# Masked attention with loads, statistics and token maxima taken tile by tile, quantizing without centring, and first steps moved across the seams

## Chip, cores and metric

One core of one Trainium2 chip runs the whole kernel in one launch. The metric is the device time in microseconds (us), as the median of three runs.

## What is computed

`x` is 4 batches of 512 tokens of 512 numbers, `ctx` 4 x 512 x 128. Two layers follow each other, with a residual after every part:

```python
x = x + masked_attention(q=ctx, k=ctx, score=layernorm(x))   # softmax((qp @ kp.T) * scale * score, masked)
x = x + quantized_gated_ffn(layernorm(x))                    # 1408 wide
x = x + latent_attention(layernorm(x), ctx)                  # 16 heads
x = x + routed_experts(layernorm(x))                         # 32 experts of rank 16, the best 2 of each token
```

The quantized part rounds to 8-bit floats (e4m3, largest value 448), each token and each row of the weights by its own largest magnitude:

```python
scale = max(abs(x)) / (448 * 6);  xr = (x / scale)[:, idx]
scale_x = max(abs(xr), axis=1) / 448;  qx = fp8(xr / scale_x)
Wr = W[:, idx];  w_scale = max(abs(Wr), axis=1) / 448;  qw = fp8(Wr / w_scale)
y = qx * scale_x @ (qw * w_scale).T * scale
...
t = silu(g) * u        # g, u: two such products, their columns in the order of down_idx
```

The attention's softmax is added to the token rows themselves: after it each token's sum has grown by one. A token's mean after the first part is therefore its mean before plus 1/512.

## The kernel before, in words

The work runs as five stages one after the other, each a block of five engine programs that wait for each other by semaphores; all engines meet at a block's end (lines 91, 342, 732 and 1074 stand for these ends in the trace). A tile is 128 tokens: 16 tiles, four to a batch. A block's end waits for the last instruction of every engine, and tiles of SBUF that outlive a stage (`x_res`, `tok`, the weights) are allotted outside it.

**Masked attention** (`stage_masked_attention`, from line 88). SyncE loads weights, biases, the whole context, and then x batch by batch, with the masks after the first batch. VectorE takes the statistics of all 16 tiles first (`statistics`, line 294), then for each tile a product of scores and normalized tokens into `a_z` (line 317), a sum with the masks that also gives the row's minimum (line 320), and the previous tile's residual update (line 308), which also accumulates the token's new sum. ScalarE converts both masks whole (lines 259, 260), copies queries and keys, and for each tile normalizes (line 268), takes the exponential (line 249) and, five tiles late (`SQUARE_LAG`), the sum of squares about the new mean (line 274). Its result rows go to `a_unread`, and only the accumulated sum is used. POOL makes `rstd` and `shift` of each batch, then issues 22 gathers of weight rows (11 of the gate's, 11 of the up projection's, by `down_idx`) and the new means of a batch (line 187) once that batch's tiles are updated.

**Quantizing** (`stage_quantize`). 50 items in the order 22 weight tiles, 16 token tiles, 12 pieces of the down weights. For each item ScalarE scales it twice, as a magnitude (line 539) and as a value (line 540), VectorE shifts (line 692) and rounds (line 697), TensorE transposes (line 629) and ScalarE keeps the result (line 551), two items later; four slots lie between. Token items are read from the tokens minus their mean, which POOL writes into `w_raw` (line 521) over the weight rows that are done. VectorE reduces the weights' maxima in four groups (`TOPS`, line 645), the centred tokens' maxima in two (line 656), and the down weights' (line 650). The products of the latent attention's 16 heads are put between the items (`heads`); SyncE loads a head's weights when the products two heads back are done. The last five tiles' squares are here too (line 545).

**Gated feed-forward** (`stage_quantized_gated`). For each tile the gate product (line 866, `g_psg`), the up product (`g_psu`), Silu, the product, again rounding and the down product; POOL adds the residual (line 816), SyncE stores the tokens and waits at the end of the stage for the stores to land.

**Latent attention** (`stage_latent_attention`). 32 units of a batch and two heads in a hardware loop, with the first experts' preparation in the tail of the last batch (`in_tail`, `expert_weights`, `expert_tokens`, by slot numbers `j`). At the start ScalarE converts the rotary key weights (line 1634), then copies the first x tiles.

**Experts** (`stage_routed_experts`). Eight pairs of tiles. For the first pair TensorE does `hidden(0)`, then the pair's scores, `hidden(1)` and only then the transposition of the scores. VectorE meanwhile waits for the gate vectors (`attr`, `wa`), multiplies and sums them (line 2010), takes statistics, and then chooses the experts.

## Time and profile before

| | us |
|---|---|
| median of three runs | 1233.0 (1232.72 to 1233.8) |
| the profiled execution, own time | 1235.1 |
| its span | 1233.3 |
| masked attention | 0 to 62.4 |
| quantizing | 64.8 to 187.8 |
| gated feed-forward | 188.4 to 353.4 |
| latent attention | 355.9 to 1106.2 |
| experts | 1106.5 to 1233.3 |

The span is the time from the first to the last instruction that the profile shows. The stages' limits are the first and the last busy instruction of each stage. In the rows below, a line of the timeline gives the start, the length, the engine (PE TensorE, DVE VectorE, ACT ScalarE, POOL GpSimd), the line of the kernel, the operation, what it writes and reads, how many instructions were put together, and in brackets the idle time ahead of it and what ended it.

### The profile page before, as it was taken

The page shows a single profiled execution, that of the slowest core. Times are in us where ns is not written, and L with a number is a line of the kernel's source. Part 1 is how long each engine was busy: PE and PEld are TensorE (multiplying, and loading weights), DVE is VectorE, ACT ScalarE, POOL GpSimd, SP SyncE. Part 2 cuts the span into 40 slices and gives each one's busy share as a digit, 9 for nine tenths or more (in the row PEclk, how much of TensorE's full clock was granted, in tenths as well). Part 3 has the DMA queues.
Part 4 walks back from the last instruction along what each step waited for, and adds up shares of the span by engine and source line. Part 5 has one row for each costly group of instructions (what it writes and reads, how often), then busy time and mean ns, then how long its engine had stood idle before and what let it go on. Part 6 is the DMA issues. An engine that isn't in the chain of part 4 may idle for free. (4 is left out here: it accounts for less than half of the span.)

```text
span 1233.3 us, 18075 instructions
## 1 busy us (share of the span) xinstructions
PE 1088.5 (88%) x5477; PEld 819.2 (66%) x5493; DVE 954.9 (77%) x1771; ACT 714.7 (58%) x1451; POOL 445.7 (36%) x410
## 2 busy tenths in 40 slices
PE   4646777988647999999999999999999999998998
PEld 1235553444325678888888888888888888876886
DVE  5979977999846777777778778778777777767874
ACT  4977895776734666565565656656556555632221
POOL 2642003666564434333343334334333334410000
PEclk9966778999877999999999999999999999998999
DMA  8645794010118462673753665654665483302001
GB/s 294 179 148 194 255 310 122 1 69 35 43 43 251 141 203 64 189 243 90 240 163 98 196 202 141 209 170 134 198 176 153 142 257 103 104 17 87 35 35 51
DMA packets 81892, 178.35 MB, mean 145 GB/s; under 512 B 9997, under 2 KB 33063, under 8 KB 81447
## 3 DMA queue, kind: packets, MB, share of 16 engines
q1 hardware_dynamic: 80071, 171.84, 44.9%
q0 software_dynamic: 1760, 5.77, 1.7%
q8 instruction: 30, 0.49, 0.2%
q14 instruction: 31, 0.25, 0.1%
HBM read 108.35 MB, written 34.62 MB: 116 GB/s over the span
## 5 line engine op out<-in xcount | busy, mean ns | idle before, releaser
L1385 POOL TENSOR_TENSOR l_prob_or_e_rows<-l_prob_or_e_rows,l_rinv 128x512 f32<-128x512 f32 x256 | 269.3, 1052 | 431.8 <-DVE l_rinv L1671 431.8
L1578 ACT ACTIVATE l_pT_or_e_work<-l_psp 128x512 fp32r<-128x512 f32 x256 | 153.3, 599 | 210.4 <-PE l_psp L1455 210.2
L1468 PE MATMUL l_psc<-l_pT_or_e_work,l_kv 128*128 128x512 f32 x768 | 243.4, 425 | 4.2 <-DVE l_pT_or_e_work L1682 4.2
L1678 DVE TENSOR_REDUCE l_nmax<-l_pss 128x1 f32<-128x512 f32 x256 | 175.8, 687 | 54.7 <-PE l_pss L1448 53.4
L1583 ACT ACTIVATE l_prob_or_e_rows<-l_pss,l_nmax 128x512 f32<-128x512 f32 x256 | 175.6, 686 | 70.9 <-DVE l_nmax L1678 70.1
L1682 DVE TENSOR_TENSOR l_pT_or_e_work<-l_psp,l_pT_or_e_work 128x512 fp32r<-128x512 f32 x256 | 176.4, 689 | 48.1 <-ACT l_pT_or_e_work L1578 45.3
L1485 PE MATMUL l_pso<-l_outw,l_cT 128*128 128x512 f32 x744 | 203.1, 395 | 1.0 <-DVE l_acc L1690 1.0
L1448 PE MATMUL l_pss<-l_kst_or_e_vw,l_qst 128*128 128x512 f32 x512 | 163.8, 401 | 3.1 <-ACT l_prob_or_e_rows L1583 3.1
L1485 PEld LDWEIGHTS l_pso<-l_outw,l_cT 128*128 128x128 f32 x744 | 137.9, 188 | 37.8 <-issue 3.1
L1455 PE MATMUL l_psp<-ident,l_prob_or_e_rows 128*128 128x128 f32 x1024 | 155.1, 274 | 0.7 <-POOL l_prob_or_e_rows L1385 0.6
L1455 PEld LDWEIGHTS l_psp<-ident,l_prob_or_e_rows 128*128 128x128 f32 x1024 | 128.2, 141 | 38.4 <-POOL l_prob_or_e_rows L1385 4.0
L1468 PEld LDWEIGHTS l_psc<-l_pT_or_e_work,l_kv 128*128 128x128 f32 x768 | 126.2, 191 | 17.6 <-DVE l_pT_or_e_work L1682 5.1
L1448 PEld LDWEIGHTS l_pss<-l_kst_or_e_vw,l_qst 128*128 128x128 f32 x512 | 95.9, 190 | 25.3 <-ACT l_prob_or_e_rows L1583 3.8
L1432 PE MATMUL l_psqk<-l_xT_or_e_uw,l_aw 128*128 128x512 f32 x384 | 104.0, 407 | 1.9 <-DVE l_kpair L1660 1.9
L1432 PEld LDWEIGHTS l_psqk<-l_xT_or_e_uw,l_aw 128*128 128x128 f32 x384 | 74.0, 194 | 21.1 <-DVE l_kpair L1660 2.0
L810 POOL TENSOR_TENSOR g_gate<-g_gate,g_up 128x1408 f32<-128x1408 f32 x16 | 51.0, 3187 | 58.7 <-DVE g_hq L917 48.5
L629 PE MATMUL w_pst<-ident_b,w_q 128*128 128x128 bf16 x196 | 24.1, 266 | 40.7 <-DVE w_q L697 40.5
L1697 DVE TENSOR_TENSOR l_cT<-l_psc,l_cT 128x512 fp32r<-128x512 f32 x64 | 44.3, 692 | 20.3 <-ACT l_cT L1594 20.1
L1671 DVE RECIPROCAL l_rinv<-l_rsum 128x1 f32<-128x1 f32 x256 | 41.4, 162 | 19.7 <-ACT l_prob_or_e_rows L1583 15.1
L1656 DVE TENSOR_TENSOR l_qst<-l_psqk,l_qst 64x512 fp32r<-64x512 f32 x64 | 44.1, 689 | 15.8 <-ACT l_qst L1556 14.8
L629 PEld LDWEIGHTS w_pst<-ident_b,w_q 128*128 128x128 bf16 x196 | 18.2, 127 | 57.0 <-DVE w_q L697 34.2
L866 PE MATMUL g_psg<-w_guT,tokens_qT 128*128 128x512 bf16 (+1 forms) x186 | 43.2, 382 | 13.8 <-DVE g_gate L922 12.0
(238 smaller groups left out, 1781.8 us busy)
## 6 DMA issues: line engine op xcount, KB each, us to landing
l_kst_or_e_vw<-l_kpair SPq DMA_DIRECT2D x128, 256.0 KB, 4.4
l_outw<-s_b SPq DMA_DIRECT2D x64, 512.0 KB, 6.6
l_aw<-s_a SPq DMA_DIRECT2D x32, 512.0 KB, 3.3
s_b<-w_bparts SPq DMA_DIRECT2D x16, 512.0 KB, 4.3
s_xT<-l_xTnext SPq DMA_DIRECT2D x12, 512.0 KB, 5.1
l_xT_or_e_uw<-s_xT SPq DMA_DIRECT2D x12, 512.0 KB, 5.1
w_outweights<-in_head_weights SPq DMA_DIRECT2D x16, 320.0 KB, 4.7
w_midweights<-in_head_weights SPq DMA_DIRECT2D x16, 288.0 KB, 4.8
```

The costliest lines, as they stand in the source:

```text
L810: pool.tensor_tensor(gate[:, m % 3, :], gate[:, m % 3, :], up[:, m % 2, :], ALU.mult).then_inc(prod_done, 1)
L1385: pool.tensor_tensor(prob[:, j % 4, :], prob[:, j % 4, :], rinv[:, j % 4:j % 4 + 1].broadcast_to([P, S]), ALU.mult).then_inc(normed, 1)
L1432: ins = pe.matmul(ps_qk[:], a_w[:, slot, x, c, :], xT[:, c, y, :], start=(c == 0 and m == 0), stop=(c == KC - 1 and m == 2))
L1448: ins = pe.matmul(ps_s[:, j % 2, :], q_st[:, pair % 2, h, t * P:(t + 1) * P], k_st[:, pair % 2, h, x, :], start=(x == 0), stop=(x == 1))
L1455: ins = pe.transpose(ps_p[:, at % 2, c * P:(c + 1) * P], prob[:, at % 4, c * P:(c + 1) * P], ident[:])
L1468: ins = pe.matmul(ps_c[:, slot, :], kv[:, x, c, :], pT[:, slot, y, c, :], start=(c == 0 and m == 0), stop=(c == TPB - 1 and m == 2))
L1485: ins = pe.matmul(out_bank(n, quad, t)[:], cT[:, slot, x, t * P:(t + 1) * P], out_w[:, quad % 2, k, y, :], start=((k, x, y) == products[0] ...
L1578: act.activation(pT[:, (at // 4) % 2, 0, :, (at % 4) * P:(at % 4 + 1) * P], ps_p[:, at % 2, :].rearrange("p (c n) -> p c n", n=P), ACT.Cop ...
L1583: act.activation(prob[:, j % 4, :], ps_s[:, j % 2, :], ACT.Exp, bias=nmax[:, j % 4:j % 4 + 1], accum_out=rsum[:, j % 4:j % 4 + 1]).then_in ...
L1678: dve.tensor_reduce(nmax[:, j % 4:j % 4 + 1], ps_s[:, j % 2, :], AX_X, ALU.max, negate=True).then_inc(max_done, 1)
L1682: dve.tensor_tensor(pT[:, slot, 1, :, cols], ps_p[:, at % 2, :].rearrange("p (c n) -> p c n", n=P), pT[:, slot, 0, :, cols].bitcast(F32), ...
L1697: dve.tensor_tensor(cT[:, slot, 1, :], ps_c[:, (at // 4) % 2, :], cT[:, slot, 0, :].bitcast(F32), ALU.subtract).then_inc(c_lo, 1)
```

## The change

Masked attention:
- x's first batch is loaded in four tiles, the masks after the first two; the context comes batch by batch, each before the next x batch; the list of indices is laid out so that each partition's indices are contiguous.
- VectorE takes the first batch's statistics and those of two tiles more (`STATS_AHEAD`), and each further tile's within the loop. Keys are made batch by batch, masks converted tile by tile. An exponential of 16 columns is the first instruction of ScalarE.
- POOL makes the new means from the old ones, and issues its gathers between the shifts of the batches (before row 6 the second, before row 17 the third, at the end the fourth). Gathers count in four semaphores, one for each group of `TOPS`.
- The squares are kept in float32 (`a_squares`, two slots), and VectorE takes each token's largest square (`top`), 16 reductions. `SQUARE_LAG` goes from 5 to 2, and all 16 tiles' squares are taken in this stage.

Quantizing: the tokens' maxima are square roots of these (a power on POOL); the two reductions over centred tokens, the centring on POOL and the five squares are gone. Tokens are scaled from `x_res` with a bias, mean by scale (`tok_bias`). The first tile's gate product runs here, between the last four items (`first_gate`), in three banks of PSUM that the heads' products leave.

Feed-forward: the first gate product is counted as done at the start; a Silu of 16 columns comes first on ScalarE; the wait for the last stores moves into the latent stage (SyncE, and ScalarE before its x copies). Latent attention: an exponential of one column first on ScalarE; the gate vectors' loads, product, sum, exponential and reciprocal are in the tail. Experts: the first pair's scores come before `hidden(0)`, their transposition in the middle of it; the third pair's statistics come after the first pair's gate.

The diff, cut to its core:

```diff
+            for t in range(2):
+                load_first(t)
+            sp.dma_start(mask8[:], d["attn_mask"].rearrange("(t p) l -> p t l", p=P)).then_inc(m_loaded, 16)
+            sp.dma_start(pad8[:], d["pad_mask"].rearrange("(o b) l -> o b l", o=1).broadcast_to([P, B, S])).then_inc(m_loaded, 16)
+            for t in range(2, TPB):
+                load_first(t)
             sp.dma_start(wT[:, 0, :], d["L0_WqT"]).then_inc(w_loaded, 16)
             sp.dma_start(wT[:, 1, :], d["L0_WkT"]).then_inc(w_loaded, 16)
+            load_ctx(0)
...
+            load_x(1)
+            sp.dma_start(w_in["idx"][:], d["down_idx"]).then_inc(w_in["idx_loaded"], 16)
+            load_ctx(1)
+            for b in range(2, B):
+                load_x(b)
+                load_ctx(b)
...
+                pool.tensor_scalar(tok["neg_mean"][:, tiles], neg_mean[:, tiles], 1.0, -1.0 / D, ALU.mult, ALU.add).then_inc(tok_means, 1)
...
+
+                w, c = ("L0_ffn_w_gate", "L0_ffn_w_up")[row // FC], row % FC
+                group = next(g for g, (first, last) in enumerate(TOPS) if first <= row < last)
+                pool.indirect_dma_start(w_in["raw"][:, row, :], None, d[w],
+                                        bass.IndirectOffsetOnAxis(ap=w_in["idx"][:, c:c + 1], axis=0)).then_inc(w_in["gathered"][group], 16)
+
+            shifts_of(0)
             pool.wait_ge(w_in["idx_loaded"], 16)
...
+            for row in range(2 * FC):
+                if row == 6:
+                    shifts_of(1)
+                if row == 17:
+                    shifts_of(2)
+                gather(row)
+            shifts_of(3)
...
                     if t == 1 and not last:
                         queries(b + 1)
+                        keys(b + 1)
                     if n + 1 < NT:
                         bias(n + 1)
 
-            pe.wait_ge(w_loaded, 80)
+            pe.wait_ge(w_loaded, 64)
             queries(0)
-            for b in range(B):
-                after(pe, k_ready, b - 1)
-                pe.matmul(ps_k[:, b % 2, :], wT[:, 1, :], ctxT[:, b * S:(b + 1) * S], start=True, stop=True).then_inc(k_mm, 1)
-            pe.wait_ge(bias_made, 3)
+            keys(0)
+            pe.wait_ge(ident_made, 1)
             bias(0)
             for b in range(B):
...
-            act.wait_ge(w_loaded, 80)
...
+            act.wait_ge(halves, 1)
+            act.activation(warm[:], m_half[:], ACT.Exp)
             act.wait_ge(m_loaded, 32)
-            act.activation(mask_bias[:], mask8[:], ACT.Copy, scale=MASKED).then_inc(bias_made, 1)
-            act.activation(pad_bias[:], pad8[:], ACT.Copy, scale=MASKED).then_inc(bias_made, 1)
+            make_mask(0)
+            make_pad(0)
             act.wait_ge(id_zero, 2)
-            act.activation(ident_h[:], ident[:], ACT.Copy).then_inc(bias_made, 1)
+            act.activation(ident_h[:], ident[:], ACT.Copy).then_inc(ident_made, 1)
+            make_mask(1)
+            act.wait_ge(w_loaded, 64)
+            keep_queries(0)
+            keep_keys(0)
...
             def square(n):
 
                 act.wait_ge(tok_means, n // TPB + 1)
-                after(act, tok_squares, n)
-                act.activation(unread[:], x_res[:, n, :], ACT.Square, bias=tok["neg_mean"][:, n:n + 1], accum_out=tok["sq"][:, n:n + 1]).then_inc(tok_squares, 1)
+                act.wait_ge(x_done, n + 1)
+                after(act, tok_maxima, n - 1)
+                act.activation(square_rows[:, n % 2, :], x_res[:, n, :], ACT.Square, bias=tok["neg_mean"][:, n:n + 1], accum_out=tok["sq"][:, n:n + 1]).then_inc(tok_squares, 1)
 
             normalize(0)
             for n in range(NT):
                 if n + 1 < NT:
                     normalize(n + 1)
                 exps(n, n % TPB)
+                if n < 2:
+                    make_mask(n + 2)
+                if n % TPB == 1 and n + 3 < NT:
+                    make_pad(n // TPB + 1)
                 if n % TPB == TPB - 2 and n + 2 < NT:
+                    keep_keys(n // TPB + 1)
                     keep_queries(n // TPB + 1)
                 if n >= SQUARE_LAG:
                     square(n - SQUARE_LAG)
-            act.wait_ge(tok_squares, NT - SQUARE_LAG)
+            for n in range(NT - SQUARE_LAG, NT):
+                square(n)
+            act.wait_ge(tok_squares, NT)
...
-            def statistics(b):
+            def statistics(n):
+
+                if n < TPB:
+                    dve.wait_ge(first_loaded[n], 16)
+                elif n % TPB == 0:
+                    dve.wait_ge(x_loaded[n // TPB - 1], 16)
+                dve.bn_stats(stats[:, n, :], x_res[:, n, :]).then_inc(stats_done, 1)
...
-                dve.scalar_tensor_tensor(x_res[:, n, :], prob[:, s, :], rinv[:, s:s + 1], x_res[:, n, :],
-                                         ALU.mult, ALU.add, accum_out=tok["sum"][:, n:n + 1]).then_inc(x_done, 1)
+                dve.scalar_tensor_tensor(x_res[:, n, :], prob[:, s, :], rinv[:, s:s + 1], x_res[:, n, :], ALU.mult, ALU.add).then_inc(x_done, 1)
...
-            for b in range(B):
-                statistics(b)
+            def top(n):
+
+                dve.wait_ge(tok_squares, n + 1)
+                dve.tensor_reduce(tok["top"][:, n:n + 1], square_rows[:, n % 2, :], AX_X, ALU.max).then_inc(tok_maxima, 1)
+
+            for n in range(TPB):
+                statistics(n)
+            moments(0)
+            for n in range(TPB, STATS_AHEAD):
+                statistics(n)
             for n in range(NT):
+                if n + STATS_AHEAD < NT:
+                    statistics(n + STATS_AHEAD)
+                    if (n + STATS_AHEAD) % TPB == TPB - 1:
+                        moments((n + STATS_AHEAD) // TPB)
                 tile(n, n % TPB, n // TPB)
+                if n > SQUARE_LAG:
+                    top(n - SQUARE_LAG - 1)
             update(NT - 1, 1)
-            dve.wait_ge(x_done, NT)
+            for n in range(NT - SQUARE_LAG - 1, NT):
+                top(n)
+            dve.wait_ge(tok_maxima, NT)
...
+STATS_AHEAD = TPB + 2
+SQUARE_LAG = 2
...
+TOPS = ((0, 2), (2, 7), (7, 14), (14, 2 * FC))
...
-                return raw[:, o - N, :], tok_inv, o - N
+                return x_res[:, o - N, :], tok_inv, o - N
...
-            for n in range(NT):
-
-                pool.wait_ge(scaled, n + 1)
-                pool.tensor_scalar(raw[:, n, :], x_res[:, n, :], neg_mean[:, n:n + 1], 1.0, ALU.add, ALU.mult).then_inc(centred, 1)
-            pool.wait_ge(halves, 1)
+            pool.wait_ge(halves, 2)
+            pool.tensor_tensor(tok_top[:], tok["top"][:], half[:], ALU.pow).then_inc(tok_maxima, 1)
...
+                if is_token(o):
+                    act.activation(part(big, o), src, ACT.Abs, bias=tok_bias[:, 1, at:at + 1], scale=by[:, 1, at:at + 1]).then_inc(sized, 1)
+                    act.activation(part(v, o), src, ACT.Identity, bias=tok_bias[:, 0, at:at + 1], scale=by[:, 0, at:at + 1]).then_inc(scaled, 1)
...
+            def first_gate(j):
+
+                if j == 0:
+                    pe.wait_ge(kept, DOWN)
+                    pe.wait_ge(mid_done, H)
+                else:
+                    pe.wait_ge(b_lo, H - 2 + j)
+                a, b = ((0, 512), (512, 1024), (1024, FF))[j]
+                for c in range(KC):
+                    pe.matmul(ps_first[:, j, :b - a], qT[:, 0, c, :], w_guT[:, c, a:b], start=(c == 0), stop=(c == KC - 1))
...
+                if o >= ALL - 4 and o < ALL - 1:
+                    first_gate(o - (ALL - 4))
...
+                dve.wait_ge(gathered[g], 16 * (last - first))
...
+                dve.wait_ge(tok_scales, 3)
+                dve.tensor_tensor(tok_bias[:], tok_inv[:], neg_mean[:].rearrange("p (o n) -> p o n", o=1).broadcast_to([P, 2, NT]), ALU.mult).then_inc(tok_scales, 1)
...
-                if o == NT:
-                    token_tops(0)
-                if o == N - 3:
-                    token_tops(1)
+                if o == N - 6:
                     make_token_scales()
-                if o == N + 2:
+                if o == 8:
...
+            sp.wait_ge(x_stored, 16 * (B - 1))
...
+            act.activation(warm[:], out_scale[:], ACT.Silu)
...
-            hidden(0, 0, ps_g, gate_out, gate_mm)
+            pe.sem_inc(gate_mm, 1)
...
+            sp.wait_ge(l_in["x_stored"], 16 * (B - 1 + TPB))
...
+            def load_gates():
+
+                sp.wait_ge(e_in["u_lo"], KC)
+                sp.dma_start(l_in["attr"], d["attr"].rearrange("(o e) a -> o e a", o=1).broadcast_to([P, E, 32])).then_inc(e_in["aw_loaded"], 16)
+                sp.dma_start(l_in["wa"], d["Wa"].broadcast_to([P, 32])).then_inc(e_in["aw_loaded"], 16)
...
+            load_gates()
...
+                if j == UNITS + 15:
+                    act.wait_ge(e_in["aw_done"], 2)
+                    act.activation(e_in["aw"][:, 1, :], e_in["aw"][:, 0, :], ACT.Exp, scale=-1.0).then_inc(e_in["aw_exp"], 1)
...
+            act.activation(warm[:], ident[:, :1], ACT.Exp)
...
+            act.wait_ge(l_in["x_stored"], 16 * (B - 1 + TPB))
...
+            def expert_gates(j):
+                aw, aw_done = e_in["aw"], e_in["aw_done"]
+                if j == UNITS + 14:
+                    dve.wait_ge(e_in["aw_loaded"], 32)
+                    dve.tensor_tensor(l_in["attr"], l_in["attr"], l_in["wa"].rearrange("p (o a) -> p o a", o=1).broadcast_to([P, E, 32]), ALU.mult).then_inc(aw_done, 1)
+                    dve.wait_ge(aw_done, 1)
+                    dve.tensor_reduce(aw[:, 0, :], l_in["attr"], AX_X, ALU.add).then_inc(aw_done, 1)
+                if j == UNITS + 19:
+                    dve.wait_ge(e_in["aw_exp"], 1)
+                    dve.tensor_scalar(aw[:, 2, :], aw[:, 1, :], 1.0, None, ALU.add).then_inc(aw_done, 1)
+                    dve.wait_ge(aw_done, 3)
+                    dve.reciprocal(aw[:, 3, :], aw[:, 2, :]).then_inc(aw_done, 1)
+                    dve.wait_ge(aw_done, 4)
...
-            def hidden(n):
+            def hidden(n, between=None):
                 pe.wait_ge(xT_lo, n + 1)
                 after(pe, hid_done, n - 1)
                 cols = slice(n % 2 * P, (n % 2 + 1) * P)
                 for c in range(KC):
+                    if between is not None and c == KC // 2:
+                        between()
...
-                if 0 < q < PAIRS:
+                if q == 0:
+                    hidden(0, between=lambda: turn_scores(0))
+                elif q < PAIRS:
                     hidden(2 * q)
+                    turn_scores(q)
...
-                if q == 0:
-                    gate_logits()
-                if q + 2 < PAIRS:
+                if q and q + 2 < PAIRS:
                     statistics(q + 2)
...
-                    if q == 0:
-                        gate_values()
                     gate(q)
+                if q == 0:
+                    statistics(2)
...
-        "down_idx": laid(inputs["L0_ffn_down_reorder_index"]),
+        "down_idx": laid(np.asarray(inputs["L0_ffn_down_reorder_index"]).reshape(FC, P), 1, 0),
```

## Rows read from the trace of the kernel before

**Rows 1.** Stretches: length, busy us of five engines, TensorE clock, DMA share, GB/s.

```profile
10.80:25.70 14.90, 8.68 (x17) 2.85 (x15) 12.03 (x40) 8.72 (x11) 3.64 (x6) 0.89 1.04 356
25.70:62.70 37.00, 21.96 (x59) 7.82 (x60) 34.53 (x98) 31.48 (x71) 24.53 (x28) 0.96 0.62 182
...
64.80:187.90 123.10, 77.59 (x453) 58.24 (x453) 108.15 (x151) 102.93 (x201) 22.54 (x22) 0.71 0.69 232
...
355.80:1106.20 750.40, 728.11 (x3640) 588.37 (x3640) 572.38 (x1102) 438.34 (x968) 295.10 (x290) 0.98 0.53 160
...
1124.70:1222.60 97.90, 96.92 (x505) 79.87 (x503) 73.19 (x246) 21.79 (x61) 3.48 (x5) 1.00 0.10 37
```

**Rows 2.** Timeline, VectorE, masked attention: start, length, instruction, idle before.

```profile
22.68 2.46 DVE L294 BATCH_NORM_STATS2 a_stats<-x_res 128x6 f32<-128x512 f32 x4
...
25.74 0.68 DVE L317 SCALAR_TENSOR_TENSOR a_z<-a_pss,a_xn 128x512 f32<-128x512 f32 x1
...
29.28 0.69 DVE L317 SCALAR_TENSOR_TENSOR a_z<-a_pss,a_xn 128x512 f32<-128x512 f32 x1
...
55.83 0.69 DVE L317 SCALAR_TENSOR_TENSOR a_z<-a_pss,a_xn 128x512 f32<-128x512 f32 x1
```

**Rows 3.** Timeline, TensorE, start of the masked attention.

```profile
7.54 2.07 PE L206 MATMUL a_psq<-a_ctxT,a_wT 128*128 128x512 f32 x2 [7.54 <-DMA a_ctxT<-in_ctxT]
9.41 4.96 PE L232 MATMUL a_psk<-a_ctxT,a_wT 128*128 128x512 f32 x8
```

**Rows 4.** Gathers, timeline of the seam, centring (minimum, median, maximum in ns).

```profile
L196 POOL DMA_INDIRECT w_raw<-in_L_ffn_w_gate,w_idx x11: 945/949/1297, 27.4 to 41.8; - x11
...
64.78 0.11 POOL L511 MEMSET w_mhalf<- 128x16 f32 x1 [2.13 <-POOLq L91]
64.83 1.22 DVE L645 TENSOR_REDUCE w_top<-w_raw 128x2 f32<-128x1024 f32 x1 [2.45 <-PEq L91]
...
L521 POOL TENSOR_SCALAR w_raw<-x_res,tok_negmean x16: 694/1261/1714, 68.1 to 105.3; 128x512 f32<-128x512 f32 x16
```

**Rows 5.** Groups by form of stages one and two (busy us, mean ns), and their timeline.

```profile
L656 DVE TENSOR_REDUCE w_toktop<-w_raw 128x8 f32<-128x4096 f32 x2 | 8.8, 4404 | 0.0
...
L268 ACT ACTIVATE a_xn<-x_res,a_shift,rstd 128x512 f32<-128x512 f32 x16 | 12.7, 800 | 0.0
...
L545 ACT ACTIVATE w_unread<-x_res,tok_negmean 128x512 bf16<-128x512 f32 x5 | 3.6, 718 | 0.0
...
116.39 0.60 ACT L551 ACTIVATE w_guT<-w_pst 128x512 bf16<-128x512 bf16 x1 [4.88 <-PE w_pst L629]
...
72.39 1.09 DVE L697 SCALAR_TENSOR_TENSOR w_q<-w_big,w_v 128x512 bf16<-128x512 bf16 x1
```

**Rows 6.** Timeline, seam from quantizing to the gated feed-forward.

```profile
186.84 0.98 ACT L551 ACTIVATE w_dT<-w_pst 128x512 bf16<-128x512 bf16 x2 [1.03 <-PE w_pst L629]
...
188.38 0.10 POOL L799 MEMSET g_htopsteps<- 128x1 f32 x1 [56.12 <-POOLq L342]
...
188.80 4.24 PE L866 MATMUL g_psg<-w_guT,tokens_qT 128*128 128x512 bf16 x11 [1.64 <-PEq L342]
...
192.88 2.54 PE L866 MATMUL g_psu<-w_guT,tokens_qT 128*128 128x512 bf16 x12
```

**Rows 7.** Timeline, seam from the gated feed-forward to latent attention.

```profile
352.14 1.26 POOL L816 TENSOR_TENSOR x_res<-x_res,g_y 128x512 f32<-128x512 f32 x1
...
355.88 0.42 ACT L1634 ACTIVATE l_krw<-l_tables 128x256 fp32r<-128x256 f32 x1 [5.17 <-PEq L732]
```

**Rows 8.** Timeline, seam from latent attention to the experts.

```profile
1100.51 1.09 ACT L1623 ACTIVATE l_pT_or_e_work<-l_pss 128x512 fp32r<-128x512 f32 x2 [6.45 <-PE l_pss L1519]
...
1106.87 3.00 PE L1940 MATMUL e_psh<-l_xT_or_e_uw,l_pT_or_e_work 128*128 128x512 f32 x12 [1.40 <-PEq L1074]
...
1112.06 1.23 DVE L2010 TENSOR_TENSOR e_attr<-e_attr,e_wa 128x1024 f32<-128x1024 f32 x1 [4.45 <-DMA e_wa<-in_Wa]
...
1124.68 2.89 PE L1940 MATMUL e_psh<-l_xT_or_e_uw,l_pT_or_e_work 128*128 128x512 f32 x12
```

149 lines of the change are left out of this document (59 added, 90 removed).

## The prediction, made before the changed kernel was run

> **What bounds the kernel now.** I read the page's busy shares, then the table of stretches [rows 1], then each seam in the timeline. One bound does not hold for the whole run. The latent attention is TensorE's: 728 of its 750 us are busy, and no instruction of its loop is edited. The experts from their second pair on are TensorE's too, 97 of 98 us. The first two stages are bound elsewhere. In the masked attention's main stretch VectorE works 34.5 of 37.0 us, so a cycle added to VectorE there is paid. Before it, from 10.8 to 25.7, VectorE takes the statistics of all 16 tiles, and only then, at 25.74, the first tile's product [rows 2]. In the quantizing stage VectorE (108) and ScalarE (103 of 123 us) alternate: one of them is always a little late, so work taken from either counts only in the stretch where that one is late. The rest is seams. What counts is therefore where each stage ends. The sum is made against the profiled span, 1233.3 us; that execution's own time is 1235.1, the median of the runs is 1233.0. I take the difference from the one to the other.
>
> **Masked attention, later by 5.1 us.** Two things oppose each other.
> (a) *An earlier start.* The loads come in the order of use, tile by tile. Before, the first matmul starts at 7.54 [rows 3], with 1.2 MB ahead of it in the queue (two weight tiles, the whole context). Now 1.9 MB go ahead: four token tiles 1.0, masks 0.5, weights 0.13, one batch of context 0.25. At 356 GB/s [rows 1] that is 2.0 us more: 9.5. Then queries (7.54 to 9.41: 1.9), keys (1.8, estimated alike), the copy of the keys (0.7, from the 0.68 of a tile-wide instruction) and the scores (1.9, as the queries): 15.8, so the first product at about 16.0 instead of 25.74. If TensorE's clock rises earlier it is 14.5; if the small bias loads or the mask copies are late, 18.5. VectorE has by then the statistics of seven tiles: the second batch lands, by the same count, at 12.4, and three `bn_stats` take 1.9. ScalarE's first table load is moved into its idle start and costs nothing there; the mask and pad conversions, now in pieces, lie beside loads.
> (b) *More work on VectorE.* After the first product there are 16 tiles at 2.21 (12 periods from 29.28 to 55.83 [rows 2]), less 0.07 for the dropped accumulator: 34.2. Nine `bn_stats` at 2.46/4: 5.5. Three moments at 0.60 (22.68 + 2.46 = 25.14, to 25.74 [rows 2]): 1.8. Sixteen new maxima of the squares: a tile costs 0.55 in the wide reduction of rows 5 and a lone instruction of this width at most 0.68 [rows 2]; I take 0.60, near the reduction: 9.6 (8.8 to 10.9). Sum 51.1, and 0.4 at the end, where the last square waits for the last residual and the last maximum for that square. 16.0 + 51.1 + 0.4 = 67.5 against 62.37 (64.83 less the 2.45 of idle time before it [rows 4]). ScalarE gets five squares more and stays below: normalize, exponential, square are some 2.2 of VectorE's 3.4 us a tile.
> New waits: VectorE's `bn_stats` of tiles 8 and 12 wait for x batches 2 and 3, with the tile's product queued behind; by the byte count they land before 30, and are wanted after 20 and 35. TensorE waits for the context of each batch, which precedes the next x batch.
>
> **Seam to quantizing, earlier by 1.9.** VectorE stands from 62.37 to 64.83, POOL from 62.65 (64.78 less 2.13) to 64.78 [rows 4]; the next seam is only 187.82 to 188.38 (186.84 + 0.98 to 188.38 [rows 6]). POOL, which issues the gathers, ends the first stage last; after the change it is through long before. I take 0.55 instead of 2.46 (bounds: gain 0 to 1.9). Quantizing so starts 3.2 later than before.
>
> **Quantizing, shorter by 5.3.** Removed on VectorE: two reductions of 4.40 over the centred tokens [rows 5]. The first is why ScalarE stands 4.88 us before 116.39 [rows 5]: taken as 4.4 of gain. The second fell where ScalarE had three items in hand; 0.3. POOL's centring goes: VectorE's rounding takes 1.09 beside it at 72.39 instead of 0.68 [rows 2, 5], twice before the second reduction of weights, 0.8. Five squares go from ScalarE; three lie where it runs without a gap, 3 x 0.71 = 2.1, the others before waits. Added: the centring becomes a bias pointer of 32 instructions. One with two pointers takes 0.80 (L268), with one 0.72 (L545; both [rows 5]): 32 x 0.08 = 2.6 us of ScalarE; some of it falls into its wait for the last long reduction, I count 2.0 (0 to 2.9). POOL's two powers and VectorE's two small products fall before they are wanted. First gate matmuls: 12, in TensorE's gaps of the last items, at most 0.3 of delay. -4.4 - 0.3 - 0.8 - 2.1 + 2.0 + 0.3 = -5.3. Bounds: -1.5, if weights by DMA for the heads hold TensorE instead, and -9.
>
> **Gated feed-forward, shorter by 3.0.** The first 12 gate matmuls took 4.24 at the start, the next 12 took 2.54 [rows 6]. Leaving 12 out moves the ramp by 2.4 if the first ones stay slow, by 4.1 if the clock is still up from the matmuls put into the stage before. I take the middle. The Silu table load (1.28) goes into the idle start; it was behind the up projection anyway.
>
> **Seam to latent attention, earlier by 1.7.** POOL's last addition ends at 353.40 (352.14 + 1.26), the next stage begins at 355.88 [rows 7]: the stores' landing lies in between. It is now waited for by SP and, before its first x copy, by ScalarE, which was free only seven microseconds into that stage; a landing 2 us in is covered. Queued behind SP's wait are only semaphore counts for TensorE's keys, wanted 12 us in. Left over is a seam of 0.6 and the issue: 2.5 - 0.8. The Exp table load goes to the start, also under cover.
>
> **Experts, earlier by 4.6.** Before, VectorE waited 4.45 for the gate vectors [rows 8], did two wide instructions of 1.2, and then statistics of tiles that had just landed, before the choice of experts. Now (steps as long as before) TensorE does the scores first (1.1), half of the hidden product, turns the scores at 2.8 after the stage's start; choice 1.3, split 0.6, weighing 2.0, two hidden tiles 1.3, split, and the second pair's scores start near 10.0, its hidden product near 11.1, against 1124.68 - 1106.87 = 17.8. Of these 6.7, 0.9 is given back when the moved statistics (1.7 us) make the next choice late, so 5.6 to 5.8; I take 5.6. At the end of latent attention the gate vectors' product and sum (1.23 [rows 8], the sum taken alike) stand on VectorE, and an Exp on ScalarE before its two copies at 1100.51 [rows 8]: the last addition ends 1.0 later. The two DMAs are issued after the weights' split, on SP behind the last output weights, with 9 us to land and nothing behind them but clearing. TensorE runs without a gap afterwards, so 4.6 stays (3 to 6).
>
> **Sum.** +5.1 - 1.9 - 5.3 - 3.0 - 1.7 - 4.6 = -11.4: 1233.0 - 11.4 = 1221.6.
>
> **Rivals.**
> *Late start.* The first product comes at 18.5 and the first seam stays at 2.46: 2.5 + 1.9 more, 1226.0. For it: TensorE starts at its low clock. Against it: the seam of rows 6. Chance 0.15.
> *Quantizing bound elsewhere.* Only 1.5 is gained there: 1225.4. For it: SP fetches each head's weights only when a product is done, and 16 heads must fit into less time. Chance 0.15.
> *Everything hidden works.* Quantizing gives 9 and the gate 4.1: 1216.8. Chance 0.10.
> *Starved gathers, ending slower.* On POOL, 17 gathers now stand before the third batch's shift, which ScalarE needs by about 42. Gathers begin near 13, one each 0.95 + 0.30 us: 13 + 17 x 1.25 + 2.8 = 37, in time. From a period of 1.54 on they hold the whole stage; at 2.2 the gain is gone. POOL's own subtraction rises from 0.69 to 1.71 beside VectorE [rows 4]; with that factor a gather's period is 2.66, and the shifts of the third and fourth batch are 22 us late: 1243.6. Against it: 22 gathers in two like groups of 11, at 945 to 1297 ns [rows 4], under a VectorE busy 93% of the time. Chance 0.08.
> The Trainium skill ("SBUF — State Buffer", "A bandwidth-pool intuition that's wrong") states that a software DMA of about 620 ns took about 3100 ns beside a VectorE copy that held the shared port. By that rule the time would be this rival's or worse; these 22 rows do not show it.
>
> **How the numbers follow.** Forecast 0.52, the rivals as given. The range takes in the first three rivals and the bounds of the start and of quantizing, 1214 to 1230; it leaves out the starved gathers. A measurement of this kernel tells some 0.2%, 2.5 us, from no change. Faster 0.90: forecast and three rivals, less 0.02 for bad bounds together. Slower 0.06, same 0.04.
>
> **What would show it.** After: the first product of VectorE near 16 and its last maximum near 67.5; no gap of 2.4 there; ScalarE's pause before the sixteenth weight item gone, token items' instructions at 0.80; the up projection first in its stage; 0.8 us of seam before latent attention; the second pair's hidden product 11 us into the experts. Wrong it would be if VectorE waits in the masked attention for a shift or an x batch, or if ScalarE's pauses in quantizing only move to the heads' loads.

## The result and the profile after

The kernel after takes **1222.06 us** (median; 1221.04 to 1222.68) against 1233.4 of the kernel before in the same rounds (1232.72 to 1235.12): a ratio of 0.9905, with a 95% interval of 0.9888 to 0.9922, or 10 to 14 us. Measured again on another chip it took 1221.47 against 1234.48, a ratio of 0.9898 (0.9883 to 0.9913). The forecast was 1221.6.

The profiled execution of after took 1221.04 with a span of 1219.3, and a second profile of it 1220.82 with 1219.0. Against the 1233.3 of before these are 14.0 and 14.3 us, more than the medians differ: that profile of before was the slowest of its four runs, the first of after the fastest of its own. Stages whose instructions are the same differ by up to 3 us between executions, so a price below is read from its own stage, and the second profile stands beside the first.

| step, us | forecast | after | second profile |
|---|---|---|---|
| end of the masked attention | +5.1 | 62.37 to 70.15: +7.8 | +6.6 |
| seam to quantizing | -1.9 | 2.46 to 0.55: -1.9 | -1.9 |
| quantizing | -5.3 | 122.99 to 115.77: -7.2 | -8.3 |
| gated feed-forward with the seam ahead of it | -3.0 | 165.58 to 161.50: -4.1 | -2.3 |
| seam to latent attention | -1.7 | 2.47 to 0.77: -1.7 | -1.7 |
| latent attention up to its tail | 0 | 731.9 to 729.5: -2.4 | -2.1 |
| its tail and the experts | -4.6 | 145.54 to 141.05: -4.5 | -4.5 |
| sum | -11.4 | -14.0 | -14.3 |

The table of stretches of after (columns as in [rows 1]):

```profile
17.50:70.20 52.70, 29.82 (x71) 10.76 (x70) 50.88 (x123) 40.22 (x89) 23.75 (x29) 0.88 0.51 184
70.70:186.50 115.80, 77.31 (x464) 57.45 (x465) 98.06 (x150) 101.72 (x191) 6.73 (x8) 0.73 0.73 247
...
1110.60:1210.90 100.30, 98.71 (x511) 81.12 (x510) 75.78 (x252) 21.89 (x61) 4.18 (x6) 1.00 0.10 38
```

VectorE is busy 50.9 of 52.7 us in the masked attention, denser than before. In quantizing it works 98 us instead of 108, POOL 6.7 instead of 22.5, and ScalarE, which lost five squares and got a dearer form of 32 instructions, 101.7 instead of 102.9. From the second pair of experts on TensorE is as full as before.

**Masked attention.** VectorE's timeline:

```profile
13.80 1.88 DVE L342 BATCH_NORM_STATS2 a_stats<-x_res 128x6 f32<-128x512 f32 x3 [4.19 <-DMA x_res<-in_x]
17.56 0.69 DVE L368 SCALAR_TENSOR_TENSOR a_z<-a_pss,a_xn 128x512 f32<-128x512 f32 x1 [1.88 <-PE a_pss L252]
...
50.24 0.68 DVE L368 SCALAR_TENSOR_TENSOR a_z<-a_pss,a_xn 128x512 f32<-128x512 f32 x1
...
53.03 0.68 DVE L368 SCALAR_TENSOR_TENSOR a_z<-a_pss,a_xn 128x512 f32<-128x512 f32 x1
...
69.46 0.69 DVE L378 TENSOR_REDUCE tok_top<-a_squares 128x1 f32<-128x512 f32 x1 [0.37 <-ACT a_squares L314]
70.70 1.22 DVE L721 TENSOR_REDUCE w_top<-w_raw 128x2 f32<-128x1024 f32 x1 [0.55 <-PEq L91]
```

The first product comes at 17.56 instead of 25.74. A period without statistics is 2.79 (50.24 to 53.03) where it was 2.21 [rows 2]. The last maximum waits 0.37 for its square, and quantizing begins 0.55 later. The gathers under it, from the list by tile (minimum, median and maximum in ns):

```profile
L211 POOL DMA_INDIRECT w_raw<-in_L_ffn_w_gate,w_idx x11: 942/946/1328, 14.3 to 29.2; - x11
L211 POOL DMA_INDIRECT w_raw<-in_L_ffn_w_up,w_idx x11: 942/946/1141, 30.4 to 44.7; - x11
```

They are as short as in [rows 4]. The first stage now ends on VectorE.

**Quantizing.** ScalarE's groups by form (busy us, mean ns), tokens and weights, and two lines of its timeline:

```profile
L605 ACT ACTIVATE w_big<-x_res,w_tokbias,w_tokinv 128x512 bf16<-128x512 f32 x16 | 13.3, 833 | 0.0
...
L608 ACT ACTIVATE w_big<-w_raw,w_inv 128x512 bf16<-128x512 f32 x22 | 16.2, 737 | 3.9 <-DVE w_inv L716 3.9
```

```profile
104.47 0.60 ACT L615 ACTIVATE w_guT<-w_pst 128x512 bf16<-128x512 bf16 x1 [2.49 <-PE w_pst L704]
...
143.08 0.60 ACT L615 ACTIVATE tokens_qT<-w_pst 128x512 bf16<-128x512 bf16 x1 [3.52 <-PE w_pst L704]
```

A token's instruction with two pointers takes 833 ns, a weight's with one 737. The wait of 4.88 for a transposition [rows 5] is gone; the longest of that kind left are 2.49, during the last reduction of weights, and 3.52, during that of the down weights.

**Seams.** The timeline around the feed-forward's start and end:

```profile
187.35 2.54 PE L935 MATMUL g_psu<-w_guT,tokens_qT 128*128 128x512 bf16 x12 [1.55 <-PEq L411]
...
346.71 1.26 POOL L884 TENSOR_TENSOR x_res<-x_res,g_y 128x512 f32<-128x512 f32 x1
...
348.74 0.10 POOL L1482 MEMSET l_mhalf<- 128x1 f32 x1 [0.77 <-POOLq L800]
```

The up product takes 2.54 where the gate product took 4.24 [rows 6]. POOL's last addition ends at 347.97, and the next stage begins 0.77 later.

**Latent attention.** This fell shorter by 2 us although its loop is unchanged. The first queries' twelve matmuls, before and after, from TensorE's timeline:

```profile
370.85 5.46 PE L1432 MATMUL l_psqk<-l_xT_or_e_uw,l_aw 128*128 128x512 f32 x12 [1.17 <-DVE l_kpair L1660]
```

```profile
363.32 3.03 PE L1516 MATMUL l_psqk<-l_xT_or_e_uw,l_aw 128*128 128x512 f32 x12 [1.17 <-DVE l_kpair L1749]
```

They took 5.46 and 3.03. The longer time lies at the lower of the clock's levels (1.2 GHz), the shorter at the higher (2.4 GHz): the granted clock of just these stretches, the third number from the end, was 0.50 before and 1.00 after. The stage's first exponential came 27.1 us after its start, now 25.3.

```profile
370.85:376.31 5.46, 5.46 (x12) 3.77 (x12) 0.94 (x2) 0.03 (x1) 5.23 (x5) 0.50 0.83 189
```

```profile
363.32:366.35 3.03, 3.03 (x12) 2.15 (x12) 1.29 (x2) 0.03 (x1) 2.87 (x4) 1.00 0.73 150
```

**Experts.** TensorE's first scores, their transposition, the second pair's hidden product, a wait behind it, the third pair's hidden product and VectorE's last instruction; then the last two in the kernel before:

```profile
1098.09 0.65 PE L2017 MATMUL e_psr<-l_pT_or_e_work,e_rw 128*64 128x256 f32 x4 [2.13 <-PEq L1149]
...
1101.63 0.47 PE L2025 MATMUL e_psr<-ident,e_scT 64*128 64x64 f32 x2
...
1110.64 2.91 PE L2036 MATMUL e_psh<-l_xT_or_e_uw,l_pT_or_e_work 128*128 128x512 f32 x12
...
1117.77 0.63 PE L2009 MATMUL e_psx<-ident,l_prob_or_e_rows 128*128 128x128 f32 x4 [0.61 <-DVE l_pT_or_e_work L2093]
...
1125.54 2.91 PE L2036 MATMUL e_psh<-l_xT_or_e_uw,l_pT_or_e_work 128*128 128x512 f32 x12
...
1215.17 0.75 DVE L2162 SCALAR_TENSOR_TENSOR e_res<-e_psv,e_ygate,l_acc 128x512 f32<-128x512 f32 x1 [1.97 <-PE e_psv L2051]
```

```profile
1138.79 2.90 PE L1940 MATMUL e_psh<-l_xT_or_e_uw,l_pT_or_e_work 128*128 128x512 f32 x12
...
1228.36 0.75 DVE L2082 SCALAR_TENSOR_TENSOR e_res<-e_psv,e_ygate,l_acc 128x512 f32<-128x512 f32 x1 [1.97 <-PE e_psv L1955]
```

The second pair's product starts 13.3 us after the last addition of latent attention (1097.33), where it was 18.5 (1106.20 to 1124.68 [rows 8]). The third pair's starts 13.2 us earlier than before, the second pair's 14.0: 0.8 was given back between them. Behind the last VectorE instruction the execution goes on for 4.2 us before and 3.4 after, although nothing there is edited.

### The profile page after: what moved, and what is told of

Read it like the earlier page. It is cut to its first block and busy times, and to the rows that moved or that the text cites. A ratio compares the mean times of both kernels' runs of the same rounds, so it can differ in the third digit from the quotient of the medians.

```text
span 1219.3 us, 18105 instructions
## 1 busy us (share of the span) xinstructions
PE 1085.0 (89%) x5477; PEld 815.2 (67%) x5493; DVE 954.0 (78%) x1770; ACT 717.8 (59%) x1460; POOL 427.4 (35%) x396
## 5 line engine op out<-in xcount | busy, mean ns | idle before, releaser
L878 POOL TENSOR_TENSOR g_gate<-g_gate,g_up 128x1408 f32<-128x1408 f32 x16 | 50.9, 3184 | 56.1 <-DVE g_hq L986 50.1
L704 PEld LDWEIGHTS w_pst<-ident_b,w_q 128*128 128x128 bf16 x196 | 18.5, 128 | 54.9 <-DVE w_q L769 29.6
L964 PE MATMUL g_psy<-w_dT,g_hqT 128*128 128x512 bf16 x169 | 45.3, 416 | 6.0 <-ACT g_hqT L907 5.4
```

Source lines behind the costliest of these rows:

```text
L878: pool.tensor_tensor(gate[:, m % 3, :], gate[:, m % 3, :], up[:, m % 2, :], ALU.mult).then_inc(prod_done, 1)
```

## The experiments

In what was expected, theory A is the author's first guess before the run, B and C are its rivals. "After" with two numbers means its two profiles.

**The kernel after again**, for a second profile and a second median, beside three others below. The table above has its result; its first queries took 3.03 again.

> The changed kernel as it is, once more, for a second profile of it and a time beside the others of this group. Theory A (the 2.4 us that its profile shows less in the latent attention's start come from TensorE's granted clock, which falls differently from one execution to the next): the time is near 1222 again, but the twelve matmuls of the first queries may take 3.0, 4.6 or 5.5 us. Rival B (the change makes that start faster each time): 3.0 again.

**Maxima back.** Centring and two reductions over centred tokens are in quantizing again; the early squares, loads, seams and experts stay.

```diff
-    dve.tensor_reduce(tok["top"][:, n:n + 1], square_rows[:, n % 2, :], AX_X, ALU.max)
+    pool.tensor_scalar(raw[:, n, :], x_res[:, n, :], neg_mean[:, n:n + 1], 1.0, ALU.add, ALU.mult)
...
+    dve.tensor_reduce(tok_top[:, tiles], raw[:, tiles, :], AX_X, ALU.max, apply_absolute_value=True)
```

> The changed kernel with the part on the tokens' maxima undone: VectorE takes no maxima in the masked attention, the squares are taken as before it only for their sum; in the quantizing stage POOL centres the tokens again, VectorE reduces them in two long reductions, and ScalarE scales without a bias. Everything else stays as changed. Theory A (VectorE bounds the masked attention, so each of the 16 maxima is paid there in full, and quantizing gave back less): the masked attention ends about 10 us earlier (16 x 0.60 and the 0.4 at its end), at 60.2 instead of 70.15; quantizing gets 3.5 longer by the prediction's terms (4.4 + 0.3 + 0.8 - 2.0), so the whole is 6 us faster than the changed kernel, near 1216. Rival B (quantizing gained more than its terms: 7.2 us as the trace of the changed kernel shows, of which 2.1 were the squares): 10 - 5.1, so 5 us faster, near 1217. Rival C (the move pays for itself, as quantizing loses 10 us or more, for instance because the gathers have not landed when it starts earlier): no difference or slower, 1222 or more.

1220.73 us, ratio 0.9889 (0.987 to 0.9907): not to be told from after. Of its timeline, the first of VectorE in quantizing; then quantizing up to the first token item that ScalarE scales, and from there to the first piece of the down weights:

```profile
63.72 1.22 DVE L708 TENSOR_REDUCE w_top<-w_raw 128x2 f32<-128x1024 f32 x1 [2.06 <-PEq L91]
```

```profile
63.72:120.69 56.97, 30.93 (x179) 24.01 (x180) 54.32 (x71) 42.39 (x79) 23.24 (x22) 0.68 0.56 190
120.69:159.50 38.81, 26.70 (x162) 19.82 (x161) 34.22 (x51) 33.13 (x66) 0.00 (x0) 0.76 0.74 253
```

VectorE is through with the first stage at 61.65, but ScalarE's squares of the last tiles go on to 63.24, so VectorE stands for 2.06; quantizing starts 5.8 to 7.0 earlier than in after, not the 10 of theory A. It then takes 121.05, 5.3 to 6.4 longer. The two are even within what the stages scatter, so neither the 6 us of theory A nor the 5 of B came. The part of the change that takes the token maxima in the first stage therefore gains nothing here: 8.8 us of wide reductions were traded for 9.6 us of narrow ones, and VectorE is nearly always busy in both stretches. In the first 80 us of quantizing VectorE works 76 (19.67 + 17.77 + 19.90 + 18.75 in windows of 20).

**No maxima at all.** Left out: the tokens' maxima; their scales come from the sums of squares.

```diff
-    if n > SQUARE_LAG:
-        top(n - SQUARE_LAG - 1)
...
-    pool.tensor_tensor(tok_top[:], tok["top"][:], half[:], ALU.pow)
+    pool.tensor_tensor(tok_top[:], tok_sq[:], half[:], ALU.pow)
```

> The changed kernel without the 16 maxima; nothing takes their place: the tokens' scales are made from the sums of squares instead, so this leaves out the tokens' maxima and the scales are other numbers, while quantizing does exactly the same instructions. It prices the maxima in the masked attention alone. Theory A: VectorE has no idle time there, so the stage ends 16 x 0.60 + 0.4 = 10.0 us earlier and the whole is 10 us faster than the changed kernel, near 1212. Rival: ScalarE, with 16 squares, becomes the bound (2.33 us a tile against VectorE's 2.19 without the maximum), so that only about 7.5 us come out, near 1214.5. The difference to the kernel with the maxima part undone is what that part is worth in the quantizing stage.

1217.0 us, ratio 0.9848 (0.9825 to 0.9871). From the timeline, ScalarE's last square and VectorE's start of quantizing:

```profile
62.75 0.70 ACT L314 ACTIVATE a_squares<-x_res,tok_negmean 128x512 f32<-128x512 f32 x1
...
64.02 1.22 DVE L717 TENSOR_REDUCE w_top<-w_raw 128x2 f32<-128x1024 f32 x1 [1.61 <-PEq L91]
```

Quantizing starts at 64.02, 5.5 to 6.7 earlier than after, although 16 x 0.6 = 9.6 us of VectorE's work are gone. Counted from the first product (17.18 here), quantizing starts after 46.8 us, in both profiles of after after 53.1 to 53.2: the price of the maxima is 6.3, not 9.6. Two things keep back the rest. VectorE waits twice for ScalarE in the loop, 1.46 and 0.82 us ahead of two products, and ScalarE's trailing squares end the stage, with a seam of 1.61 instead of 0.55. The median is 4.5 to 5.1 below those of after.

**Statistics first.** All 16 tiles' statistics and the four moments stand before the first tile again; loads as in after.

```diff
-STATS_AHEAD = TPB + 2
+STATS_AHEAD = NT
```

> The changed kernel with VectorE's statistics of all 16 tiles ahead of its loop, as before the change; the new order of loads stays. Theory A (VectorE's work is the same, and the interleaving only fills idle time): the first product moves from 17.6 to about 23, when the last x batch has landed (about 20) and its statistics and moments are done (3.1), but the tiles behind it run at 2.79 instead of 3.39 us, so the stage ends at about 70.9 instead of 70.15 and the whole is 0.8 us slower. Rival B (what counts is the start of the loop): 5.5 us slower.

1229.39 us, ratio 0.9947 (0.9928 to 0.9966). VectorE's timeline:

```profile
23.27 2.47 DVE L342 BATCH_NORM_STATS2 a_stats<-x_res 128x6 f32<-128x512 f32 x4 [1.56 <-DMA x_res<-in_x]
...
26.34 0.68 DVE L368 SCALAR_TENSOR_TENSOR a_z<-a_pss,a_xn 128x512 f32<-128x512 f32 x1
...
32.01 0.69 DVE L368 SCALAR_TENSOR_TENSOR a_z<-a_pss,a_xn 128x512 f32<-128x512 f32 x1 [2.07 <-PE a_pss L252]
```

The last batch's statistics wait 1.56 us for its landing, the first product slips to 26.34, and behind it TensorE's scores come 2.07 late. The stage ends at 73.69, 3.5 to 4.8 later than after. The same instructions in another order cost this, as the two waits (1.56 and 2.07) are loads and scores that the loop otherwise covers. It is neither the 0.8 of theory A nor the 5.5 of B. The median lost 7.3 to 7.9; the rest lies in later stages whose code is the same (its first queries took 4.60) and was not placed.

**Gate product back** at the head of the feed-forward.

```diff
-    if o >= ALL - 4 and o < ALL - 1:
-        first_gate(o - (ALL - 4))
...
-    pe.sem_inc(gate_mm, 1)
+    hidden(0, 0, ps_g, gate_out, gate_mm)
```

> The changed kernel without the first gate product in the quantizing stage; it stands at the start of the feed-forward again. Theory A (the first 12 matmuls there ran at TensorE's lower clock and took 4.24, and with the product moved the clock is still up): 4.1 us slower, with the first 12 matmuls of that stage at over 4 us again; quantizing is not shorter without them, or by 0.3 at most. Rival B (the moved product is worth only 12 matmuls at full speed): 2.4 us slower. Rival C (the product moved was hidden at its old place by the wait of VectorE or ScalarE): less than 1 us.

1225.1 us, ratio 0.9926 (0.9908 to 0.9943). TensorE's first gate matmuls:

```profile
187.99 4.47 PE L933 MATMUL w_heads_or_g_psg<-w_guT,tokens_qT 128*128 128x512 bf16 x11 [1.82 <-PEq L411]
```

They start slow again (eleven of the twelve are recorded, as in [rows 6]). From the first matmul to the last addition the stage takes 165.3 instead of 160.6 and 162.1, so 3.2 to 4.7; in the medians it is 3.0 to 3.6. Quantizing without them, 116.5, is no shorter: that they hide there is shown.

**Order of the experts' first pair back**, with the gate vectors still prepared early.

```diff
+    if q == 0:
+        hidden(0)
     if q < PAIRS:
         scores_of(q)
-    if q == 0:
-        hidden(0, between=lambda: turn_scores(0))
...
     hidden(2 * q + 1)
+    if q == 0:
+        turn_scores(q)
```

> The changed kernel with TensorE's order in the experts' first pair as before the change: the first hidden product, then the scores, their transposition after the second hidden product; the gate vectors stay in the latent attention's tail and the third pair's statistics behind the first gate. Theory A (the chain through the transposed scores sets the start): they are turned at 7.4 us after the stage's first matmul instead of 4.0, so the second pair's hidden product comes 3.3 us later, and the whole is 3.3 us slower. Rival B (VectorE's gate vectors and statistics were what the choice waited for, and moving those was the gain): less than 1 us.

1228.99 us, ratio 0.9959 (0.9944 to 0.9975). TensorE's timeline:

```profile
1102.51 4.57 PE L2036 MATMUL e_psh<-l_xT_or_e_uw,l_pT_or_e_work 128*128 128x512 f32 x12 [2.12 <-PEq L1149]
...
1111.13 0.33 PE L2025 MATMUL e_psr<-ident,e_scT 64*128 64x64 f32 x2
...
1119.70 3.31 PE L2036 MATMUL e_psh<-l_xT_or_e_uw,l_pT_or_e_work 128*128 128x512 f32 x12
```

The scores turn 8.6 us into the stage instead of 3.5, and the second pair's hidden product starts at 17.2 instead of 12.6, counted from the first matmul. From the first matmul to the end it is 125.3 instead of 121.2: 4.1 us lie in this stage. The median lost 6.9 to 7.5. In this profile the rest lies where the code is the same: 1.0 at the start, with the first product at 18.58 instead of 17.56, and 3.4 in the feed-forward with the seam ahead of it, whose up product took 4.22 instead of 2.54.

**Wait for the stores back** at the feed-forward's end; the two waits for them inside the latent attention are gone.

```diff
     sp.dma_start(x_rows[:, n, :], x_res[:, n, :]).then_inc(x_stored, 16)
+sp.wait_ge(x_stored, 16 * (B - 1 + TPB))
```

> The changed kernel with the wait for the last stores at the end of the feed-forward again instead of inside the latent attention. Theory A (the stores' landing was the seam, and under the latent attention's start it is covered): the seam is 2.5 us instead of 0.77, and the whole 1.7 us slower. Rival B (the landing comes back as a wait in the latent stage, or the seam hides other work): no difference. Rival C (the longer seam also leaves TensorE idle for longer and its clock low in the first queries): 1.7 and up to 2.4 more, with the twelve matmuls at 5.5 us.

1227.93 us, ratio 0.9946 (0.9932 to 0.9961). The timeline of the seam and of the first queries:

```profile
352.35 0.10 POOL L1482 MEMSET l_mhalf<- 128x1 f32 x1 [2.44 <-POOLq L800]
...
367.32 5.46 PE L1516 MATMUL l_psqk<-l_xT_or_e_uw,l_aw 128*128 128x512 f32 x12 [1.17 <-DVE l_kpair L1748]
```

The seam is 2.44 again, 1.7 longer. The first queries take 5.46 again. From the last addition of the feed-forward to that of latent attention it is 753.4 instead of 749.4: the seam and the 2.4 of the clock together. That the longer seam brings the slower queries is not shown: they also took 5.46 behind a short seam, in "TensorE busy" below. The median lost 5.9 to 6.5; the other 2 us lie in stages whose code is the same and were not placed.

**Pieces.** In the kernel after, the last reduction of weights is cut into four pieces and the down weights' into four, spread over the items.

```diff
-    if o == 11:
-        weight_tops(3)
+    if 8 <= o < 12:
+        last_weight_tops(o - 8)
...
-    if o == N + 5:
-        down_tops()
+    if o in (15, 19, 23, 27):
+        down_tops((o - 15) // 4)
```

> The changed kernel with two of VectorE's long reductions in the quantizing stage cut into pieces: the last eight weight tiles' maxima in four reductions of two tiles before items 8 to 11, the down weights' in four of one row block before items 15, 19, 23 and 27, where the stretch shows VectorE at 15.3 of 20 us. Theory A (a long reduction costs because ScalarE runs out of finished items behind it, as the two removed ones did): ScalarE's waits of 2.49 and 3.52 us go, and the stage is 4 us shorter (bounds 2 to 6), near 1218. Rival B (VectorE's work sets the stage, wherever it stands): no difference. Rival C (the heads' weights by DMA take over): less than 1.5 us, with TensorE waiting for them.

1220.37 us, ratio 0.9884 (0.9866 to 0.9903). ScalarE's longest wait in quantizing from 100 on, and TensorE's first up product:

```profile
115.17 0.60 ACT L615 ACTIVATE w_guT<-w_pst 128x512 bf16<-128x512 bf16 x1 [2.16 <-PE w_pst L704]
...
183.93 4.22 PE L943 MATMUL g_psu<-w_guT,tokens_qT 128*128 128x512 bf16 x12 [1.31 <-PEq L411]
```

ScalarE's waits of 2.49 and 3.52 are gone and one of 2.16 is new. Quantizing takes 112.5, 2.2 to 3.3 less, but the up product took 4.22 instead of 2.54 in this execution, and in the median 1.1 to 1.7 are left, within the intervals.

**Bias loads first.** The two small bias loads, for which TensorE's first matmul waited, go ahead of everything.

```diff
+    sp.dma_start(bias_qk[:, 0:1], d["L0_xattn_bq"].rearrange("(p o) -> p o", o=1))
+    sp.dma_start(bias_qk[:, 1:2], d["L0_xattn_bk"].rearrange("(p o) -> p o", o=1))
     for t in range(2):
         load_first(t)
```

> The changed kernel with the two small loads of the biases issued first instead of behind the first batch's context. In four profiles the first matmul waits for the last of them, until 10.5 to 12.1 us; before the change they lay early and it began at 7.5. Theory A (their 256 packets of 4 bytes, late in the queue, hold the start): the first matmul comes at about 9.5, when the context has landed, the first product near 16.0, and the whole is 1 to 1.5 us faster, near 1220.5. Rival B (the small packets take the same time wherever they stand, and now hold the first token tiles and masks): the first matmul as late as before, no difference or up to 1 us slower.

1224.59 us, ratio 0.9923 (0.991 to 0.9936): no gain. The issue of the first context load and TensorE's first matmul:

```profile
5.55 0.43 SPq L167 DMA_DIRECT2D a_ctxT<-in_ctxT  x1
...
10.86 2.04 PE L229 MATMUL a_psq<-a_ctxT,a_wT 128*128 128x512 f32 x2 [10.86 <-DMA a_ctxT<-in_ctxT]
```

The first matmul starts at 10.86 and now waits for the context, issued at 5.55 where the second bias load was: 512 bytes and 256 KB in that place are equally late. In the kernel after, too, the context came little ahead of the biases: it was issued at 4.59, and the quickest of the four context loads took 5.9 us to land, so it was not there before 10.5. The up product took 4.22 again, 1.7 us of what is lost; the rest was not placed.

**Maxima back, all in pieces, biases first.** The kernel of "maxima back" with the pieces above, the tokens' reductions in eight pieces of two tiles, and the bias loads first.

```diff
+    if o in (12, 13, 14, 16, 17, 18, 20, 21):
+        token_tops((12, 13, 14, 16, 17, 18, 20, 21).index(o))
```

> The changed kernel with the maxima part undone (as in the first experiment), the long reductions of quantizing in pieces (the weights' as in the experiment on pieces, the centred tokens' in eight of two tiles before items 12 to 21), and the biases loaded first. Theory A (each of ScalarE's waits of 2.6 to 4.3 us there comes from a long reduction, and goes with the pieces): quantizing takes 121 less 8, 113 us, while the masked attention keeps the 7 us; with 1 us from the biases the whole is near 1211. Rival B (with the tokens' maxima back, VectorE's 107 us of work and its starts set that stage, and pieces change little): near 1218. Rival C (POOL's centring beside VectorE stretches both): between them, with VectorE's instructions at over 1.0 us.

1219.27 us, ratio 0.9886 (0.9871 to 0.9902). One of its stretches in quantizing:

```profile
102.95:122.95 20.00, 12.04 (x75) 9.19 (x73) 19.90 (x29) 12.77 (x25) 1.61 (x1) 0.76 0.59 207
```

Quantizing takes 118.6, 2.5 less than with whole reductions. In the first 80 us VectorE works 78.5 (19.69 + 19.77 + 19.90 + 19.12): cutting the reductions cannot help further where their sum is the bound. That is rival B's case, and not the 113 us and the 1211 of theory A.

**TensorE busy at the start of latent attention.** 24 transpositions that nobody reads stand before the first real ones.

```diff
+    for _ in range(24):
+        pe.transpose(ps_o[:, :P], ident[:], ident[:])
```

> The changed kernel with 24 transpositions of the identity, which nobody reads, at the start of TensorE's program in the latent attention, where it otherwise stands for six us. Theory A (TensorE's idle time of ten us ahead of that stage's first work is what takes its clock down, and this sets how long the first units take): the granted clock of the stage's first 17 us is above the 0.72 of the changed kernel, the twelve matmuls take 3.0, and the first exponential comes earlier than 25.3 us after the stage's start, by up to 1.5; the whole is 0 to 1.5 us faster. Rival B (the clock has nothing to do with it, or the stage's start hangs on VectorE and ScalarE alone): no difference. Rival C (the transpositions delay the first real ones): up to 1 us slower.

1223.22 us, ratio 0.9919 (0.9904 to 0.9935). TensorE's timeline:

```profile
350.28 4.29 PE L1614 MATMUL l_pso<-ident 128*128 128x128 f32 x24 [4.21 <-PEq L800]
356.10 0.66 PE L1618 MATMUL l_pss<-ident,l_prob_or_e_rows 128*128 128x128 f32 x4 [1.53 <-DVE l_prob_or_e_rows L1871]
...
364.83 5.46 PE L1516 MATMUL l_psqk<-l_xT_or_e_uw,l_aw 128*128 128x512 f32 x12 [1.17 <-DVE l_kpair L1751]
```

The real transpositions behind them take 0.66 for four instead of 1.12, so the clock had risen; the granted clock from 350.2 to 364.5 was 0.86. Yet the first queries took 5.46, and the granted clock of just these twelve matmuls was 0.50. None of the expectations held: keeping the engine busy from fourteen to ten microseconds ahead does not decide at which level the queries run.

**Maxima back, pieces, and the last two squares in quantizing.** This is meant to take the seam of "maxima back" away: ScalarE's two trailing squares move behind the block's end. Bias loads are where after has them.

```diff
-    for n in range(NT - SQUARE_LAG, NT):
-        square(n)
-    act.wait_ge(tok_squares, NT)
+    act.wait_ge(tok_squares, NT - SQUARE_LAG)
...
+    for n in range(NT - SQUARE_LAG, NT):
+        act.activation(unread[:], x_res[:, n, :], ACT.Square, bias=neg_mean[:, n:n + 1], accum_out=tok_sq[:, n:n + 1])
```

> The changed kernel with the maxima part undone and the reductions in pieces as in the experiment before (the biases stay where the change puts them), and the last two tiles' squares moved from the end of the masked attention to the start of quantizing, where ScalarE waits 2.3 us for VectorE's first scales. Theory A (without the maxima the first stage ends on ScalarE's two trailing squares, 2.07 us after VectorE's last update instead of 0.55): the seam is 0.6 us, ScalarE's wait at the start of quantizing takes the squares, and the whole is 1.5 us faster than that experiment, near 1218 by the ratio. Rival B (the squares then delay the first scaled item, as VectorE bounds the start of quantizing): the seam is shorter, but quantizing longer by the same, no difference.

**1218.22 us**, ratio 0.9862 (0.9842 to 0.9882), the lowest median of a kernel here that computes everything: its interval lies just below those of after, by some 0.4%. Its interval overlaps those of "pieces" and of "maxima back, all in pieces". The timeline of the seam:

```profile
63.40 0.72 ACT L630 ACTIVATE w_unread<-x_res,tok_negmean 128x512 bf16<-128x512 f32 x1 [0.80 <-PEq L91]
63.43 1.22 DVE L711 TENSOR_REDUCE w_top<-w_raw 128x2 f32<-128x1024 f32 x1 [0.55 <-PEq L91]
```

VectorE ends at 62.88 and starts quantizing 0.55 later; the squares lie in ScalarE's idle time while VectorE reduces the first maxima, and the first item is scaled 1.86 us after the start, as without them. Yet quantizing takes 120.1, 1.5 longer than in "maxima back, all in pieces": most of that lies behind the start of the down weights and was not placed. That the seam's 1.5 is gained in the total is therefore not shown. In this execution the first product was late (19.18) and the first queries slow (5.18), so the profile does not flatter it.

## Why the prediction was right, and where it was wrong

The total was right, 1222.06 for 1221.6, and both seams were (-1.9, -1.7). Part of the closeness of the total is luck, as terms missed in opposite directions: the masked attention was 1.5 to 2.7 dearer, quantizing 1.9 to 3.0 and latent attention 2.1 to 2.4 better. The profiled steps add up to 14.0, 2.6 more than forecast, where the medians differ by 11.3.

**Masked attention: start and loop mis-sized.** The step that failed is "At 356 GB/s [rows 1] that is 2.0 us more: 9.5." The first matmul began at 10.95 and 10.49, and up to 10.95 the queues had moved 213 GB/s on average. SyncE's issues show what the byte count hid; first the context load's issue in before, then in after that of the context, of the second bias, and the first matmul:

```profile
2.62 0.43 SPq L156 DMA_DIRECT2D a_ctxT<-in_ctxT  x1
```

```profile
4.59 0.43 SPq L167 DMA_DIRECT2D a_ctxT<-in_ctxT  x1
...
5.54 0.43 SPq L179 DMA_DIRECT2D a_bqk<-in_L_xattn_bk  x1
...
10.95 2.08 PE L229 MATMUL a_psq<-a_ctxT,a_wT 128*128 128x512 f32 x2 [10.95 <-DMA a_bqk<-in_L_xattn_bk]
```

Each issue takes 0.43 and the next follows 0.47 later. Before, the context's issue was the fifth, at 2.62, and the matmul came 4.9 later; after, the last load that it needs is the eleventh, at 5.54, and it came 5.4 later. "Bias loads first" gives 5.55 and 5.3. Issue and bytes grow together in these kernels, so which of them sets the landing was not tried; the issues would have given 10.5. The queries, keys and scores then took as long as forecast: the first product follows the first matmul by 6.6 where the forecast had 6.5 (5.8 in the second profile). The second batch, forecast at 12.4 by the same count, let VectorE's statistics begin at 13.80 and 14.50; in the second profile these, and no longer TensorE, set the first product, at 16.30. In the loop the maxima cost 0.60 as forecast, but the period without them is 2.19 (2.79 less 0.60) where 2.14 was counted: a dropped accumulator's read of 0.07 saved 0.02. VectorE needed 52.6 after the first product, not 51.5. The final wait was 0.37 for 0.4.

**Quantizing: right direction, the pointers mis-sized.** The squares were sized well: "maxima back" has them out and the first gate product in, and its quantizing is 1.9 shorter than before, where -2.1 + 0.3 = -1.8 was forecast. The other terms can be read from "maxima back" against after. Two stretches of after, cut at the same items as the two shown there:

```profile
70.70:122.56 51.86, 30.53 (x179) 23.43 (x180) 46.78 (x73) 42.11 (x80) 6.73 (x8) 0.70 0.61 203
122.56:161.52 38.96, 27.22 (x163) 20.28 (x162) 31.64 (x46) 35.44 (x65) 0.00 (x0) 0.72 0.78 260
```

Up to the first token item, reductions and centring gave 56.97 less 51.86, so 5.1, and 6.4 in the second profile (50.59). Forecast were 4.4 + 0.3 + 0.8 = 5.5, so in sum these were sized well; how the gain divides between the two reductions was not separated. VectorE's work fell by 7.5 there (54.32 to 46.78): not every microsecond taken from it counts. What failed is "I count 2.0 (0 to 2.9)", the price of the bias pointers. The token items' stretch took 38.81 without them and 38.96 and 39.27 with them, so 0.2 to 0.5; in the other kernels whose code there is the same it took up to 40.1, so at most 1.3. ScalarE was busy for only 33.1 of the 38.8 us without the pointers and for 35.4 of 39.0 with them: most of the added work went into its waits. The last stretch is 0.3 to 0.5 shorter. So 1.5 to 1.8 of the 1.9 to 3.0 that quantizing did better in these profiles are the pointers'. The instructions themselves got dearer by 0.096 (833 less 737) instead of 0.08, 3.1 us of ScalarE for 2.6.
By the Trainium skill ("ScalarE: Activation LUTs", "What ACT_TABLE_LOAD costs") each pointer operand of one number per partition adds about 93 ns to an instruction of ScalarE; the trace agrees, with 96.

**Feed-forward: the middle of two levels.** -3.0 was the middle between 2.4 and 4.1, but a first product takes one of two durations, not one between: 2.54 in both profiles of after and 4.22 in four of the twelve profiles that have it first in its stage ("order", "pieces" and both with the bias loads first). The granted clock of these stretches is 1.00 in the first profile of after and 0.60 in "pieces". In the first profile the stage with its seam gave the 4.1 of the fast case, in the second only 2.3: 0.35 of the difference lies in the seam, 1.5 in the stage behind, whose code is the same, and was not placed. Taking the gate out is worth 3.2 to 4.7 in the stage and 3.0 to 3.6 in the medians.

**Latent attention: not foreseen.** "no instruction of its loop is edited" was held to mean zero. Its start gave 2 us by the clock. It is not a steady gain: the first queries took 5.46 in "wait for the stores back" and in "TensorE busy". What sets the level there stays open.

**Experts: close in part by luck.** The -4.5 for -4.6 holds 0.8 that lies behind the last VectorE instruction, where nothing is edited. Up to that instruction tail and experts are 3.7 shorter. The step that failed is "its hidden product near 11.1": it came 12.6 us after the stage's first matmul, so 5.3 earlier instead of 6.7. The steps were not "as long as before": the first hidden product took 2.67 + 1.89 = 4.6 instead of 3.0, with a granted clock of 0.52 in its first half (1099.03 to 1101.60). In "TensorE busy" and in the last experiment it took 3.2, at 1.00 in the latter, and the second pair's hidden product came 11.1 us after the first matmul, as forecast. The moved statistics were to give back 0.9; 0.8 was given back, with TensorE waiting 0.61 for VectorE ahead of the third pair. The tail cost 0.64 for 1.0.

**The rivals.** *Late start*: the first product, 17.56, lies between, and the seam of 2.46 did not stay. *Quantizing bound elsewhere* did not happen. *Everything hidden works* came about in part: quantizing gave 7.2 to 8.3 of the 9, the gate 4.1 in one profile. *Starved gathers*: 22 gathers took 942 to 1328 ns with 0.30 between two, a period of 1.25 for most, beside a VectorE that was busy 97% of the time; the third batch's shift was written at 38.8 (37 forecast, wanted by 42). The factor of 2.5 that POOL's own subtraction showed does not carry over to them.
The Trainium skill ("SBUF — State Buffer", "A bandwidth-pool intuition that's wrong") states that a software DMA waits for the end of a VectorE copy that holds the shared port; these runs do not show that beside the instructions that VectorE has here.

## What to carry to other kernels

Work that moves from one stage where an engine is the bound to another where the same engine is the bound gains nothing by moving; add up that engine's busy time over the stretch (76 of 80 us here) before believing that a reduction was hidden, and look which engine ends the stage once the work is gone. Moving the head of a stage over its border, a wait for stores, a first product, the first scores, paid what the seams' rows had shown. The transfer that starts a stage came as late as its place in the queue made it, 512 bytes as late as 256 KB. And work added to an engine costs little where that engine has waits to spare (here 0.2 to 0.5 of 3.1 us in after), so look at the stretch it falls into.

## What the runs showed of the hardware

- The first twelve matmuls of a stage fall into a fast or a slow group. The up product took 2.5 or 4.2 in kernels whose code there is the same, with granted clocks of 1.00 and 0.60, the first queries 3.0 or 4.6 to 5.5, with 1.00 and 0.50 where they took 3.0 and 5.5. Raising the clock to 0.86 with 24 transpositions did not bring the queries to the higher level; before them the engine pauses for 1.17 us, in that kernel and in after alike.
- In twelve profiles (all but "statistics first") the first matmul came at 10.5 to 13.5 us and the first product at 16.3 to 19.2: the start of a launch scatters by 3 us, as much as most of the steps that were weighed here.
- The granted clock does not show every slow start: TensorE's first two query matmuls of the launch took 2.08 (10.95), the second batch's two took 1.02 (18.57), and it is 1.00 in both stretches.
- Dropping `accum_out` from VectorE's residual update saved 0.02 us a tile, not the 0.08 that the accumulator's read shows in the timeline: there the next product already starts with that read (both at 29.28 before).
